# The inverse root of six layer norms: one power on GpSimd, or ten small steps on VectorE

### What does this kernel compute?

```python
def _layernorm(x, axis=-1, eps=1e-05):
    m = jnp.mean(x, axis=axis, keepdims=True)
    v = jnp.var(x, axis=axis, keepdims=True)
    return (x - m) / jnp.sqrt(v + eps)
...
x = x + cross_attention(_layernorm(x), ctx_768)   # 16 heads, LoRA weights, 252 + 4 context rows
x = x + self_attention(_layernorm(x))             # 16 heads, causal, relative bias
x = x + ffn(_layernorm(x))                        # 256 -> 1024 -> 256, inputs rounded by blocks of 32
```

### What was edited?

The bit pattern and the two correction steps (ten dependent instructions on one column, twelve instructions for the first norm's two columns) are removed from VectorE. GpSimd computes var ** -0.5 in one instruction, at the places in its own program that the calls of inverse_root show; VectorE waits for it before it normalises. VectorE also no longer waits for its own adding of eps.

```diff
-RSQRT_GUESS = 0x5F1FFFF9
-RSQRT_SLOPE, RSQRT_TOP = 0.703952253, 2.38924456
...
-        newton = sb("newton", [P, TILES])
-        newton2 = sb("newton2", [P, TILES])
+        minus_half = sb("minus_half", [P, TILES])
...
+            def inverse_root(n):
+
+                part = slice(0, TILES) if n == 0 else slice((n - 1) % TILES, (n - 1) % TILES + 1)
+                pool.wait_ge(S["ln_var"], n + 1)
+                if n == 0:
+                    pool.wait_ge(S["minus_half_ready"], 1)
+                pool.tensor_tensor(rstd[:, part], var[:, part], minus_half[:, part], ALU.pow).then_inc(S["rstd_ready"], 1)
+
             fill = pool.to_reg(NEG)
+            pool.memset(minus_half[:], -0.5).then_inc(S["minus_half_ready"], 1)
 
             pool.memset(fcrow[:], 0.0).then_inc(S["fcrow_zero"], 1)
             query_zeros(0)
             pool.memset(ones[:], 1.0).then_inc(S["ones_c"], 1)
+            inverse_root(0)
...
                 if i == 10:
                     finish_weights(1)
+                if i == 11:
+                    inverse_root(1)
 
             stage_b_zeros()
             causal(0)
+            inverse_root(2)
             causal(1)
+            inverse_root(3)
+            inverse_root(4)
             c_hidden_rounded(0)
...
-            passed = {"ln_step": 0, "ln_aggr": 0, "ln_var": 0}
-
-            def then(name, instruction):
-
-                passed[name] += 1
-                instruction.then_inc(S[name], 1)
-                dve.wait_ge(S[name], passed[name])
-
             def variances(tiles, first):
 
                 for n, t in enumerate(tiles):
                     dve.wait_ge(S["ln_stats"], first + n + 1)
-                    then("ln_aggr", dve.bn_aggr(mv[:, t, :], stats[:, t, :]))
+                    dve.bn_aggr(mv[:, t, :], stats[:, t, :]).then_inc(S["ln_aggr"], 1)
                 part = slice(tiles[0], tiles[-1] + 1)
-                then("ln_var", dve.tensor_scalar(var[:, part], mv[:, part, 1], EPS, None, ALU.add))
-
-            def scaled_square(part):
-
-                r, f = rstd[:, part], newton[:, part]
-                if part.stop - part.start == 1:
-                    then("ln_step", dve.scalar_tensor_tensor(f, r, var[:, part], r, ALU.mult, ALU.mult))
-                else:
-                    then("ln_step", dve.tensor_tensor(f, r, r, ALU.mult))
-                    then("ln_step", dve.tensor_tensor(f, f, var[:, part], ALU.mult))
-
-            def bit_root(part):
-
-                r, f, g = rstd[:, part], newton[:, part], newton2[:, part]
-                then("ln_step", dve.tensor_scalar(f.bitcast(I32), var[:, part].bitcast(I32), 1, None, ALU.logical_shift_right))
-                then("ln_step", dve.tensor_scalar(r.bitcast(I32), f.bitcast(I32), -1, RSQRT_GUESS, ALU.mult, ALU.add))
-
-                scaled_square(part)
-                then("ln_step", dve.tensor_scalar(f, f, -RSQRT_SLOPE, RSQRT_SLOPE * RSQRT_TOP, ALU.mult, ALU.add))
-                then("ln_step", dve.tensor_tensor(r, r, f, ALU.mult))
-
-                scaled_square(part)
-                then("ln_step", dve.tensor_scalar(g, f, 0.375, -1.25, ALU.mult, ALU.add))
-                then("ln_step", dve.tensor_tensor(g, g, f, ALU.mult))
-                then("ln_step", dve.tensor_scalar(g, g, 1.875, None, ALU.add))
-                then("ln_step", dve.tensor_tensor(r, r, g, ALU.mult))
+                dve.wait_ge(S["ln_aggr"], first + len(tiles))
+                dve.tensor_scalar(var[:, part], mv[:, part, 1], EPS, None, ALU.add).then_inc(S["ln_var"], 1)
 
             def normalise(dst, t):
...
                 variances(range(TILES), 0)
-                bit_root(slice(0, TILES))
+                dve.wait_ge(S["rstd_ready"], 1)
                 for t in range(TILES):
...
                 variances([t], TILES + t)
-                bit_root(slice(t, t + 1))
+                dve.wait_ge(S["rstd_ready"], 2 + t)
                 normalise(bxn[:], t).then_inc(S["bxn_ready"], 1)
...
                 variances([t], 2 * TILES + t)
-                bit_root(slice(t, t + 1))
+                dve.wait_ge(S["rstd_ready"], 4 + t)
                 normalise(cxn[:], t).then_inc(S["cxn_ready"], 1)
```

More of the change, by code:

```diff
@@ L214, in build @@
             ipa_full ipa_done vipa_in0 vipa_in1
-            ln_stats ln_aggr ln_var ln_step xn_ready xnT_full xnT_done
+            minus_half_ready ln_stats ln_aggr ln_var rstd_ready xn_ready xnT_full xnT_done
             ctx_hi_ready ctx_lo_ready ctx_split k_full k_hi_ready k_done v_full v_done q_full q_hi_ready q_done kipa_hi_ready kipa_done
```

### What did one profiled run look like?

The page is one execution under the profiler, slowest core; times in us unless marked ns, Lnnn a source line. Parts: engine busy times, 40 slices in busy tenths (PEclk is TensorE's granted clock), DMA queues, the critical chain, the costliest instruction groups (busy, mean ns, idle before and its releaser), DMA issues.

```text
span 201.0 us, 3415 instructions; the slowest of 8 cores (190.7 to 201.0 us)
## 1 busy us (share of the span) xinstructions
PE 163.1 (81%) x1236; PEld 126.7 (63%) x1236; DVE 138.9 (69%) x371; ACT 84.9 (42%) x192; POOL 45.4 (23%) x62
## 2 busy tenths in 40 slices
PE   0022499998998399989999999999989999983564
PEld 0001392986955288868888888888658996761132
DVE  1656907099599969899656858672537958668991
ACT  2044021395455436656754665252123443625412
POOL 6015405470099100035110060000040040000210
PEclk9999999999999879999999999999999999999755
DMA  5999999826900000000595003302412410000001
GB/s 110 237 275 225 202 221 252 208 72 183 332 4 5 3 0 0 7 0 0 135 313 242 3 2 81 134 0 104 85 25 104 86 25 0 2 3 0 0 0 54
DMA packets 14423, 18.76 MB, mean 93 GB/s; under 512 B 5531, under 2 KB 9891, under 8 KB 14406
## 3 DMA queue, kind: packets, MB, share of 16 engines
q1 hardware_dynamic: 14406, 18.54, 34.4%
HBM read 17.16 MB, written 1.32 MB: 92 GB/s over the span
## 4 chain that ended last, share of the span: by engine, by line
PE 63%; DVE 18%; DMA 10%; ACT 3%; issue 3%; SPq 2%; DVEq 0%
PE bank L1162 8%; PE bank L1231 7%; DMA lora_raw_q<-in_lora 7%; PE bank L1179 6%; PE bank L1192 5%; PE bank L1224 4%; PE bank L1309 4%; PE bank L1323 4%; DMA w_raw<-in_w_fc 4%; PE bank L1334 3%; PE bank L1206 3%; PE bank L1146 3%; DVE w_amax L849 2%; PE bank L1347 2%; DVE lora_parts_k L766 2%
## 5 line engine op out<-in xcount | busy, mean ns | idle before, releaser
L506 ACT ACTIVATE kT_hi<-bank 128x504 fp32r<-128x504 f32 x16 | 9.4, 590 | 25.8 <-PE bank L1162 25.8
L429 POOL CAST kT_hi<-kipa 128x8 fp32r<-128x8 f32 x16 | 3.7, 231 | 52.8 <-PE bank L1192 43.3
L534 ACT ACTIVATE pr<-bank,negmax 128x252 f32<-128x252 f32 x32 | 14.7, 466 | 0.0
L444 POOL TENSOR_SCALAR_AFFINE_SELECT ex<-ex 64x1024 f32<-64x1024 f32 x4 | 4.6, 1140 | 39.3 <-DMA ex<-z_scratch 39.1
L829 DVE COPY oT<-bank 128x128 f32<-128x128 f32 x16 | 4.6, 289 | 12.0 <-PE bank L1224 11.9
L1104 PE MATMUL bank<-lora_parts_k 96*128 96x512 f32 x4 | 2.0, 554 | 13.4 <-DVE lora_parts_k L766 13.4
L513 ACT ACTIVATE v<-bank 128x512 f32<-128x512 f32 (+1 forms) x16 | 9.6, 598 | 7.5 <-PE bank L1179 7.5
L1224 PEld LDWEIGHTS bank<-pT,v 128*64 128x64 f32 x256 | 8.8, 137 | 5.6 <-issue 3.9
L1192 PE MATMUL bank<-kT_hi,qbd_hi 128*128 128x256 f32 x32 | 10.6, 330 | 1.5 <-DVE kT_lo L790 1.5
L1206 PE MATMUL bank<-ident,pr 128*128 128x128 f32 x64 | 9.9, 277 | 2.0 <-DVE pr L824 2.0
L1224 PE MATMUL bank<-pT,v 128*64 128x64 f32 x256 | 11.0, 228 | 0.1
(11 more groups left out here) (173 smaller groups left out, 465.0 us busy)
## 6 DMA issues: line engine op xcount, KB each, us to landing
w_ipa<-in_W_ipa SPq DMA_DIRECT2D x4, 384.0 KB, 11.5
ctx_raw<-in_ctxT SPq DMA_DIRECT2D x2, 512.0 KB, 14.8
a_wk<-in_Wk SPq DMA_DIRECT2D x2, 512.0 KB, 15.2
a_wv<-in_Wv SPq DMA_DIRECT2D x2, 512.0 KB, 16.3
a_wq<-in_Wq SPq DMA_DIRECT2D x2, 512.0 KB, 16.0
a_wo<-in_Wo SPq DMA_DIRECT2D x1, 1024.0 KB, 15.4
w_raw<-in_w_fc SPq DMA_DIRECT2D x1, 1024.0 KB, 7.1
w_raw<-in_w_proj SPq DMA_DIRECT2D x1, 1024.0 KB, 10.4
```

The source lines that it names most:

```text
L534: m = act.activation(pr[q][:, b, 0:ORG], s_view[q][:, b, 0:ORG], ACT.Exp, bias=negmax[q][:, 0, b:b + 1], accum_out=sums[q][:, 0, b:b + 1])
```

### What were the times without the change?

| what | before |
|---|---|
| time, median of 3 (lowest, highest) | 204.29 us (203.41, 218.38) |
| profiled execution, slowest core from first to last instruction (span) | 201.0 us |
| spans of the 8 cores in it | 190.7 to 201.0 us |
| TensorE matmul / VectorE / ScalarE / GpSimd busy | 81% / 69% / 42% / 23% |
| share of the chain of waits: TensorE, VectorE, DMA | 63%, 18%, 10% |
| 151 to 180 us: TensorE busy, VectorE busy, granted clock | 28.19 of 29.00 us, 22.51 us, 1.00 |
| 180 to 201 us: TensorE busy, VectorE busy, granted clock | 10.89 of 21.00 us, 14.52 us, 0.71 |

### Did it help?

Change in run time: +1.4%.

| | before | changed |
|---|---|---|
| median of 5 (lowest to highest, without the three runs named below) | 204.29 us (203.0 to 204.38) | 207.16 us (206.47 to 207.16) |
| profiled execution, slowest core | 201.0 us | 205.4 us |
| VectorE busy / instructions | 138.9 us / 371 | 129.0 us / 319 |
| GpSimd busy / instructions | 45.4 us / 62 | 47.9 us / 68 |
| TensorE matmul busy | 163.1 us | 164.0 us |

The ratio is 1.0145, 95% interval 1.0103 to 1.0188: on the 203.8 us that the runs of before average, 2.95 us slower (2.1 to 3.8). One run of before and two of the changed kernel, disturbed at 218 to 220 us, are left out of the ratio and the average.

The account below looks back on a forecast made before the run. It took TensorE's program order to set the time at tile 1's second norm and VectorE's chain of waits at its third. Sum: +2.6 - 1.4 = +1.2 us on 204.29, about 205.5 us, 8 in 10 between 203.2 and 208.0.

Parts of the forecast that it names:

- GpSimd's order makes TensorE take up bxn 2.6 us later: Second norm of tile 1: the power waits behind causal(0), so TensorE gets bxn at 150.5 instead of 147.84, 2.6 us lost.
- The last norm of tile 1 gains 1.4 us: Third norm of tile 1: two hand-overs of 0.15 and a power of 0.35, 0.65 us, replace 2.05 us on VectorE.
- The other four norms count nothing: The remaining norms lie beside a busy TensorE or before a load that lands later, so nothing was counted.
- What comes after the wait only shifts with it: Behind the late bxn of tile 1, TensorE is the chain and later work shifts with the 2.6 us lost.
- strongest way past the 2%: Power costs 1.5 us, adding 1.15 at both norms; idle at 148 lowers TensorE's clock, one or two us more: 209.3 us.

### Why was the prediction right in its direction and short in its size?

The forecast was 205.5 us, within 2% but slower, 203.2 to 208.0; measured were 207.16 us. It said +1.2 us, and 2.95 us (2.1 to 3.8) came. The range held the result, but one term of the sum was missing.

**The main cause.** GpSimd takes its instructions in order, and the root for the second norm of tile 1 stands behind the causal mask of tile 0, which waits for a DMA. TensorE, which before the change found bxn ready, stood idle for 3.0 us on the slowest core, and then its matmuls ran at half the clock for a while. With that one power moved ahead of the mask and all else as changed, the kernel took 202.07 us, ratio 0.9919 (0.9882 to 0.9957), against 1.0145 as changed. With that one root alone on GpSimd, behind the mask, the kernel took 209.47 us, ratio 1.0264 (1.0206 to 1.0321).

**Point by point.**

- GpSimd's order makes TensorE take up bxn 2.6 us later: right. (The prediction's own terms add up to 2.7.) In the median core it was 2.77 us later. The wait was on a norm whose ten small steps had cost nothing before, since bxn was ready 1.25 us before TensorE took it up.
- The last norm of tile 1 gains 1.4 us, 0.65 us in place of 2.05: right in sum, by luck, with terms off that cancel. The power took 0.55 us, not the 0.35 allowed; the hand-overs took 0.07 and 0.03 us, not 0.15 each. The end of the kernel, from the last residual on, became 1.52 us shorter in the median core. On two cores it became 2.2 us shorter, with a mean granted clock of 0.81 and 0.82 there against 0.72 on the slowest core, so the clock has a part in what this end costs.
- The other four norms count nothing: borne out. The chain of waits of the changed kernel goes through two powers only, those of the second and the last norm of tile 1. With the power moved ahead of the mask, the stretch from the last copy of the cross attention's output (oT) to the last residual of stage B is the same as before to 0.01 us, and the kernel gained 1.65 us (0.9 to 2.4), where the last norm had promised 1.4.
- What comes after the wait only shifts with it: this is the step that failed. It took the matmuls behind the wait to run as fast as before. From the transpose of bxn to the query products of tile 1 they took 7.64 us in place of 6.08 in the median core, because the granted clock was 0.50 (1.2 GHz) for 3.4 us of them, and for 6.8 us on the slowest core: a term of +1.56 us, more than half of the wait's own size, that the sum had at zero. The prediction named a falling clock, worth a microsecond or two, only as its strongest way past the 2%, together with a power of 1.5 us. The power took 0.55 us, but the clock fell, on all eight cores. With three matmuls put in front of the wait, so that TensorE stood idle for 0.9 us at most, the same stretch took 6.13 us at a granted clock of 1.00, and the kernel 204.39 us, ratio 1.0015 (0.9976 to 1.0054), though bxn was just as late.

With that term, the prediction's own sum is +2.6 + 1.6 - 1.4 = +2.8 us, beside the 2.95 us measured.

**How it could have been read.** The rows of the kernel before had all that was needed for the wait. For the clock they had two hints. The last 20 us, where TensorE works about half of the time, were granted 0.71 of it, while the stretch around the transpose had 1.00 with idle times of half a microsecond. And in the first stage seven of the eight cores had, once, 3.4 us at 0.50; on core 7 that came after idle times of TensorE of 2.04 and 1.24 us, the longer one somewhat shorter than the wait that was forecast. (Core 5, with 1.90 us of idle time there, kept 1.00, so this was a hint and no certainty.) The rows of core 7 (timeline, then a stretch with the columns us, busy us of TensorE's matmuls and weight loads, VectorE, ScalarE and GpSimd, granted clock, DMA share, GB/s):

```profile
66.78 0.66 PE L1206 MATMUL bank<-ident,pr 128*128 128x128 f32 x4 [2.04 <-DVE pr L824]
...
69.20:72.60 3.40, 3.00 (x11) 2.44 (x10) 3.04 (x10) 0.39 (x1) 0.39 (x2) 0.50 0.02 5
```

The Trainium skill, "TensorE: Matmul & The Clock Gate", section "What's actually happening", says that the throttled clock is the default and that activity releases it. The trace of the changed kernel agrees in that 0.50 came after idle time and 1.00 came back while TensorE worked without a pause; these rows don't show which of the two is the default.

A price that didn't show: the Trainium skill, "GPSIMD Engine Reference", section "Instruction dispatch", tells of approximately 6 us that the first call to a freshly loaded kernel (a routine of GpSimd's) additionally takes. Here, on core 0 of the changed kernel, the first power of the program began 0.08 us after its variance was ready and took 0.70 us on two columns, and the later ones took 0.54 to 0.56 us on one, so this execution shows no such price for the power.

### What carries over to other kernels?

When work goes to another engine that takes its program in order, its price is not only its duration but also what stands ahead of it there: look for the semaphore or DMA that the neighbour waits for, and put the small, urgent instruction first. A new idle time of TensorE can cost more than its length: in the two kernels with the late bxn (as changed, and with that one root alone on GpSimd), idle times of 2.2 to 3.6 us brought half the clock for 3.4 or 6.8 us on 15 of 16 cores. Count the matmuls behind such a wait at half the clock for a while, and if the wait can't be removed, repeated matmuls may be cheaper than idling. Ten steps that overlap with something are free; the same ten steps on the last dependent chain are worth 1.4 us, so judge each call of a helper by its place.

### What did the runs show of the hardware?

- In the changed kernel the granted clock still read 1.00 through 3.04 us without one matmul on the slowest core, and fell to 0.50 only 0.1 us after TensorE had resumed, on the other cores 0.6 to 2.0 us after. The price falls on the work after the wait.
- How long the low clock lasts differs from core to core for nearly the same wait: 3.4 us on seven cores and 6.8 us on one, behind idle times of 3.01 and 3.04 us for instance; the stretch grew by 1.45 us on one core and by 2.90 us on another. In the kernel with that one root alone on GpSimd, one core kept 1.00 through and behind 2.48 us of idle time.
- A power on GpSimd over 128 partitions took 0.54 us for one column and 0.70 us for two columns (the latter was also the first of the program), against 2.05 us for the ten dependent steps on VectorE, of 0.15 to 0.22 us each. The way to GpSimd and back cost 0.10 us in all beside the power itself.
